# A seven-sweep graph kernel written out step by step, with one ring of loads, two sets of shared banks and its last sweep run inside the sixth

## What was changed

All steps are written out as straight code instead of loops on registers. One order of units, made by four functions, drives every engine. The loads go through one ring of eight unit buffers in that order; four more buffers (`extra`) keep five of sweep 1's diagonal blocks until their second use and hold the squares later on. The vectors are read by TensorE in place, with no staging copy. The shared accumulators exist twice, by odd and even strips, and are opened by the first real matmul instead of by a matmul with zeros. Of a sweep's diagonal blocks the last four are moved to the end of the sweep, around the posts of its last strip and of the next sweep's first. Sweep 7 has no loop of its own: its 28 blocks, called "lower", are run inside sweep 6, each as soon as its vector is there, and its diagonal blocks carry the identity, which GpSimd adds into the loaded unit. The row additions of strip 0's other blocks move from sweep 1 to the last strip of sweep 2, where the transposed pass loads them again.

```diff
-TURNED = (1, 2, 7)
+TURNED = (1, 2)
+RING = 8
+HELD = (0, 1, 2, 3, 7)
+def first_sweep(T, unit, post, turn, degrees):
+    def block(kind, s, u, units=range(NQ)):
+        for q in units:
+            unit(kind, 1, s, u, q)
+    for j in range(T - 1, 0, -1):
+        block("alone", 0, j)
+    turn(1, 0)
+    block("own", 0, 0)
+    for s in range(1, T):
+        rights = list(range(T - 1, s, -1))
+        lefts = list(range(s))
...
+        for n in range(max(len(rights), len(lefts))):
+            if n < len(rights):
+                block("alone", s, rights[n])
+            if n == 0:
+                degrees(s - 1)
+                if s - 1 in HELD:
+                    block("diag", s - 1, s - 1)
+            if n < len(lefts):
+                block("shared", s, lefts[n])
+        turn(1, s)
+        block("own", s, s)
+def between(T, k, unit, post, turn, degrees):
+    def some(d, units):
+        for q in units:
+            unit("diag", k, d, d, q)
+    some(T - 3, (0,))
+    post(k, T - 1)
+    some(T - 3, (1, 2, 3))
+    some(T - 2, (0, 1))
+    some(T - 1, range(NQ))
+    if k == 1:
+        turn(2, 0)
+    some(T - 2, (2, 3))
+    post(k + 1, 0)
+    if k == 1:
+        degrees(T - 1)
+    some(T - 4, range(NQ))
+def middle_sweep(T, k, unit, post, turn, degrees):
+    for s in range(1, T):
+        for u in range(s):
+            for q in range(NQ):
+                unit("shared", k, s, u, q)
+                if s > 1 and u == 0 and q == 0:
+                    post(k, s - 1)
...
+            if u == 0 and 3 <= s < T - 1:
+                for q in range(NQ):
+                    unit("diag", k, s - 3, s - 3, q)
...
+def last_sweeps(T, unit, post):
...
+    block("shared", 1, 0)
+    for s in range(2, T):
+        block("shared", s, 0, (0,))
+        post(6, s - 1)
+        block("shared", s, 0, (1, 2, 3))
+        for n in range(1, s):
+            block("shared", s, n)
+            if n == s - 1:
+                block("diag", s - 2, s - 2)
+            if s < T - 1 or n < s - 2:
+                block("lower", n - 1, s - 1)
+    block("lower", T - 4, T - 2, (0,))
+    post(6, T - 1)
+    block("lower", T - 4, T - 2, (1, 2, 3))
+    block("lower", T - 3, T - 2)
+    block("diag", T - 2, T - 2, (0, 1))
+    block("lower", 0, T - 1)
+    block("diag", T - 2, T - 2, (2, 3))
+    for r in range(1, T - 1):
+        block("lower", r, T - 1)
+        post(7, r - 1)
+    block("diag", T - 1, T - 1)
+    post(7, T - 2)
+    post(7, T - 1)
...
-        diag = sb("diag", [P, NQ, 2, SW])
-        tri = sb("tri", [P, NQ, 2, SW])
-        sq = sb("sq", [P, NQ, 2, SW])
+        ring = sb("ring", [P, RING, 2, SW])
+        extra = sb("extra", [P, NQ, 2, SW])
...
+        shared_ps = [ps(f"shared_ps{b}", [P, NI, BANK]) for b in range(2)]
+        sum_ps = [ps("sum_ps0", [P, BANK]), ps("sum_ps1", [P, BANK])]
...
+            for key in loads:
+                kind, k, s, u, q = key
+                row, col = (s, u) if k == 1 else (strip(k, s), strip(k, u))
+                slot, landed, _ = slot_of(key)
+                if is_kept(key):
+                    if kept_no[key] >= NQ:
+                        wait_for_slot(list(kept_no)[kept_no[key] - NQ])
+                elif ring_no[key] >= RING:
+                    wait_for_slot(ring_loads[ring_no[key] - RING])
+                sp.dma_start(slot.rearrange("p b i -> p (b i)"),
+                             adj[(row * T + col) * NQ + q]).then_inc(landed, 16)
...
+                for b in range(2):
+                    both = vecs[:, col * NT + 2 * q + b].rearrange("p g d -> p (g d)")
+                    flags = dict(start=opens and b == 0, stop=closes and b == 1,
+                                 skip_group_check=True)
...
+            first_sweep(T, unit, post, turn, degrees)
+            between(T, 1, unit, post, turn, degrees)
+            for k in range(2, 6):
+                middle_sweep(T, k, unit, post, turn, degrees)
+                between(T, k, unit, post, turn, degrees)
+            last_sweeps(T, unit, post)
```

More of the change, by code:

```diff
@@ new lines, in last_sweeps, with block @@
+def last_sweeps(T, unit, post):
+    def block(kind, s, u, units=range(NQ)):
+        for q in units:
+            unit(kind, 6, s, u, q)
+    block("shared", 1, 0)
[22 more added lines that the diff above has]
+    post(7, T - 1)
@@ L61, in graph_layers @@
     T = NTILES // NT
[L62 to L86, removed]
@@ L107, in diags_used, with strip, nothing @@
[L107 to L126, removed]
+    assert adj.shape[0] == T * T * NQ and T == 8
+    def strip(k, s):
+        return strip_of(k, s, T)
+    def nothing(*_):
+        pass
@@ new lines, in graph_layers, with note, done, block_done @@
+    units = []
+    def note(*key):
+        units.append(key)
+    first_sweep(T, note, nothing, nothing, nothing)
+    between(T, 1, note, nothing, nothing, nothing)
+    for k in range(2, 6):
+        middle_sweep(T, k, note, nothing, nothing, nothing)
+        between(T, k, note, nothing, nothing, nothing)
+    last_sweeps(T, note, nothing)
+    unit_no = {key: n for n, key in enumerate(units)}
+    assert len(unit_no) == len(units)
+    def done(key):
+        return unit_no[key] + 1
+    def block_done(kind, k, s, u):
+        return done((kind, k, s, u, NQ - 1))
@@ new lines, in is_kept, with is_summed @@
+    def is_kept(key):
+        return key[0] == "own" and key[2] in HELD
+    loads = [key for key in units if not (key[0] == "diag" and key[1] == 1 and key[2] in HELD)]
+    ring_loads = [key for key in loads if not is_kept(key)]
+    ring_no = {key: n for n, key in enumerate(ring_loads)}
+    kept_no = {key: n for n, key in enumerate(key for key in loads if is_kept(key))}
+    def is_summed(key):
+        kind, k, s, u, q = key
+        return (k == 1 and (kind == "own" or kind == "shared" or (kind == "alone" and s > 0))
+                or (kind, k, s) == ("shared", 2, T - 1))
@@ new lines, in is_squared, with only_squared @@
+    def is_squared(key):
+        kind, k = key[:2]
+        return (kind == "shared" and 3 <= k <= 6) or (kind == "diag" and k + 1 in BY_SQUARE)
+    def only_squared(key):
+        return is_squared(key) and not (key[0] == "shared" and key[1] in (3, 6))
+    square_no = {key: n for n, key in enumerate(key for key in units if is_squared(key))}
+    squares = list(square_no)
+    eye_no = {key: n for n, key in enumerate(
+        key for key in units if key[0] == "diag" and key[1] == 6)}
+    folds = [key[:4] for key in units if key[4] == NQ - 1 and key[0] in ("diag", "lower")]
@@ new lines, in graph_layers @@
+    fold_no = {key: n for n, key in enumerate(folds)}
+    opened = [key[:4] for key in units if key[4] == 0 and key[0] in ("diag", "lower")]
+    bank_of = {}
+    for n, key in enumerate(opened):
+        kind, k, s, u = key
+        if k == 6:
+            bank_of[key] = (n % 4 if (kind, u) == ("lower", T - 1) or u == T - 2 and (
+                kind == "diag" or s >= T - 4) or u == T - 1 else n % 2)
+        else:
+            bank_of[key] = {T - 1: 2, T - 2: 0, T - 3: 1, T - 4: 1}.get(s, s % 2) if k > 1 or s >= T - 4 else 1
@@ L128, in strips_before, with kept_before @@
+    before_in_bank = {}
+    in_bank = {}
+    for key in opened:
+        before_in_bank[key] = in_bank.get(bank_of[key])
+        in_bank[bank_of[key]] = key
+    def kept_before(k, s):
+        return (T - 1) * (k - 1) + s
     def strips_before(k, s):
         return T * (k - 1) + s
[L131 to L145, removed]
@@ L322, in _ @@
         def _(sp):
-            first = slice(FIRST_USED[0] * NT, (FIRST_USED[0] + 1) * NT)
+            first = slice((T - 1) * NT, T * NT)
             sp.dma_start(resid[:, first, :], x[:, first, :]).then_inc(x_loaded[0], 16)
[L326 to L332, removed]
-                        sp.wait_ge(rows_added, NQ * (row - T) + q + 1)
-                    after(sp, diag_used[q], used)
-                    sp.dma_start(diag[:, q].rearrange("p b i -> p (b i)"), adj[first + q]).then_inc(
-                        diag_landed[q], 16)
@@ L339, in load_t @@
-            def load_t(i, j, n, row, lag=0, slots=tri, landed=tri_landed, used=tri_used):
-                first = (i * T + j) * NQ
-                for q in range(NQ):
-                    computed(sp, adj[first + q], n)
-                    if row is not None:
-                        sp.wait_ge(rows_added, NQ * (row - lag) + q + 1)
-                    after(sp, used[q], n)
-                    sp.dma_start(slots[:, q].rearrange("p b i -> p (b i)"), adj[first + q]).then_inc(
-                        landed[q], 16)
@@ new lines, in copy_turned @@
+            def copy_turned(k, s):
+                other = D * (k % 2)
+                to = sum_sb[other:other + D, :].rearrange("p (c h j) -> p c h j", h=2, j=P)
+                n = turns_before(k, s)
+                act.wait_ge(turned, n + 1)
+                after(act, post_done, strips_before(k, s))
+                for h in range(2):
```

(228 more changed lines are left out.)

849 lines of the change are left out of this document (283 added, 566 removed).

## The program it belongs to

```python
h = relu(layernorm(x))
for k in range(2):                                   # layer 0
    h = tanh(concatenate([adj @ h, h], axis=1) @ W0[k])
x = x + h
h = relu(layernorm(x))                               # layer 1
x = x + F - B * h - R * sum(h * (adj @ h), axis=1)
h = relu(layernorm(x))                               # layer 2
for W, b in three pairs:
    h = ((adj * adj) @ h) @ W.T + b
x = x + h
h = relu(layernorm(x))                               # layer 3
deg = (adj + eye).sum(axis=1); dinv = deg ** -0.5
x = x + (dinv * ((adj + eye) @ (dinv * h))) @ W3
```

## The kernel as it stood

| | before |
|---|---|
| time, median of 3 | 3588.05 us (3582.34 to 3590.76) |
| span of the profiled execution | 3583.3 us |
| TensorE matmuls (PE) busy | 3395.6 us, 95% |
| VectorE (DVE) busy | 1125.2 us, 31% |
| ScalarE (ACT) busy | 1151.6 us, 32% |
| GpSimd (POOL) busy | 417.3 us, 12% |
| chain that ended last | PE 86%, DMA 7%, DVE 5%, issue 1% |
| read from HBM | 1122.47 MB, 314 GB/s over the span |
| mean granted TensorE clock | 0.977 |

### Profiler output for the unedited kernel

The page is one execution under the profiler, slowest core; times in us unless marked ns, Lnnn a source line. Parts: engine busy times, 40 slices in busy tenths (PEclk is TensorE's granted clock), DMA queues, the critical chain, the costliest instruction groups (busy, mean ns, idle before and its releaser), DMA issues.

```text
span 3583.3 us, 40584 instructions
## 1 busy us (share of the span) xinstructions
PE 3395.6 (95%) x12734; PEld 1410.3 (39%) x12734; DVE 1125.2 (31%) x1640; ACT 1151.6 (32%) x911; POOL 417.3 (12%) x598
## 2 busy tenths in 40 slices
PE   5899999998999998999999999999999899998877
PEld 1334444444444443333334444444444333333322
DVE  8888977665221115221121000110000411112000
ACT  5000000000000005565556555565555344451000
POOL 3222311101100000000000000000000000000000
PEclk9999999998999999999999999999999999999999
DMA  8898977874888886888878888688888588888998
GB/s 336 353 375 359 385 295 293 303 252 170 328 306 312 312 308 250 325 330 309 297 305 319 318 317 319 264 328 321 320 319 305 216 322 331 310 298 325 373 400 351
DMA packets 157030, 1125.09 MB, mean 314 GB/s; under 512 B 18624, under 2 KB 18880, under 8 KB 20160
## 3 DMA queue, kind: packets, MB, share of 16 engines
q1 hardware_dynamic: 153936, 1120.21, 81.3%
q10 hardware_dynamic: 3056, 4.42, 0.3%
HBM read 1122.47 MB, written 2.10 MB: 314 GB/s over the span
## 4 chain that ended last, share of the span: by engine, by line
PE 86%; DMA 7%; DVE 5%; issue 1%; POOL 0%; ACT 0%; SPq 0%; DVEq 0%; POOLq 0%; ACTq 0%
PE shared_ps L681 43%; PE shared_ps L671 22%; PE next_ps L616 9%; PE alone_ps L616 7%; DMA tri<-adj_units 5%; PE post_ps L708 3%; DVE scratch L1002 2%; PE turn_ps L647 2%; DMA sq<-adj_units 1%; PE shared_ps L603 0%; DMA diag<-adj_units 0%; DMA resid<-x_rows 0%; DVE alone_moved L941 0%; DVE sum_sb L943 0%; POOL stage L412 0%
## 5 line engine op out<-in xcount | busy, mean ns | idle before, releaser
L528 ACT ACTIVATE sq<-tri 128x2048 f32<-128x2048 f32 x448 | 850.4, 1908 | 724.3 <-DMA tri<-adj_units 431.5
L671 PE MATMUL shared_ps<-tri,stage 128*64 128x512 f32 x1792 | 785.5, 596 | 14.4 <-POOL stage L412 14.4
L681 PE MATMUL shared_ps<-tri,stage 128*128 128x512 f32 x1792 | 781.6, 597 | 6.8 <-POOL stage L412 6.8
L671 PE MATMUL shared_ps<-sq,stage 128*64 128x512 f32 x1792 | 785.5, 596 | 0.0
L681 PE MATMUL shared_ps<-sq,stage 128*128 128x512 f32 x1792 | 782.5, 598 | 2.3 <-POOL stage L412 2.3
L990 DVE TENSOR_TENSOR sum_sb<-shared_ps,partial 64x1024 f32<-64x1024 f32 x35 | 42.8, 1223 | 1667.9 <-PE shared_ps L603 1667.9
L681 PEld LDWEIGHTS shared_ps<-tri,stage 128*128 128x128 f32 x1792 | 337.2, 191 | 424.9 <-issue 417.0
L681 PEld LDWEIGHTS shared_ps<-sq,stage 128*128 128x128 f32 x1792 | 338.1, 191 | 421.4 <-issue 418.9
L412 POOL COPY stage<-vecs 128x512 f32 (+1 forms) x336 | 228.5, 680 | 1942.4 <-PE shared_ps L603 632.4
L671 PEld LDWEIGHTS shared_ps<-tri,stage 128*64 128x64 f32 x1792 | 241.9, 137 | 498.9 <-issue 483.5
L415 POOL COPY stage<-vecs 128x256 f32 (+1 forms) x224 | 162.7, 729 | 1170.2 <-PE alone_ps L616 287.0
(11 more groups left out here) (92 smaller groups left out, 1488.2 us busy)
## 6 DMA issues: line engine op xcount, KB each, us to landing
tri<-adj_units SPq DMA_DIRECT2D x784, 1024.0 KB, 4.9
diag<-adj_units SPq DMA_DIRECT2D x172, 1024.0 KB, 9.5
sq<-adj_units SPq DMA_DIRECT2D x112, 1024.0 KB, 7.5
out_rows<-sq ACTq DMA_DIRECT2D x8, 256.0 KB, 2.0
resid<-x_rows ACTq DMA_DIRECT2D x1, 1536.0 KB, 10.8
resid<-x_rows SPq DMA_DIRECT2D x1, 256.0 KB, 4.1
resid<-x_rows ACTq DMA_DIRECT2D x1, 256.0 KB, 4.5
w_top<-w_right ACTq DMA_DIRECT2D x2, 112.0 KB, 4.3
```

Of the source, the lines that this page charges most:

```text
L528: nc.scalar.activation(sq[:, q], src[:, q], ACT.Square).then_inc(squared[q], 1)
L671: of_a, of_w = [nc.tensor.matmul(shared_ps[g * D:(g + 1) * D, i, :], both[:, g * D:(g + 1) * D], src[:, q, b, cols], start=False, stop=Fal ...
L681: first = nc.tensor.matmul(shared_ps[:, i, :], both, src[:, q, b, cols], start=False, stop=False, skip_group_check=True)
```

## A guess before measuring

The prediction took TensorE to bound the kernel outside its ends and loads to bound sweep 7. About 3,270 us of TensorE work plus remaining waits at the start, strips, sweep boundaries and end summed to 3,390 us, range 3,340 to 3,480.

## Timing with the edit

Change in run time: -7.5%.

| | before | after |
|---|---|---|
| time, median | 3585.52 us (3582.34 to 3590.76) | 3315.32 us (3314.64 to 3318.09) |
| span of the profiled execution | 3583.3 us | 3312.9 us |
| TensorE matmuls (PE) busy | 3395.6 us, 95% | 3254.8 us, 98% |
| GpSimd (POOL) busy | 417.3 us | 29.3 us |
| read from HBM | 1122.47 MB, 314 GB/s | 1156.02 MB, 350 GB/s |

The ratio of after to before is 0.9247 (95% interval 0.9231 to 0.9262): 270 us, or 7.5%, less. 3,390 us had been forecast, and the range from 3,340 to 3,480 us does not hold the result.

What follows compares the result with a forecast made beforehand.

Steps and rivals of the forecast that it cites:

- TensorE as the limit between the ends: Outside the kernel's ends, TensorE was said to bind: a shared block every 13.99 us, a single block taking 7.01 us.
- the loads as the limit of sweep 7: In sweep 7 loads were said to bind: about 9.9 us a single block for 7 us of work.
- its sentence on them: Said sweep 7's 28 blocks now run between sweep 6's shared blocks, 20.9 us of TensorE for 19.8 us of loads a pair.
- the last single blocks: At the kernel's end, the last eleven single blocks in a row at load pace were put at about 25 us.
- the last post and store: At the very end of the kernel, the final post and store were put at 7 us.
- the matmul work: Whole kernel: 168 shared blocks (2,332 us), 112 single (785 us), 56 posts, 16 turns and degree sums, about 3,270 us.
- 120 us of waits left: Across the kernel, time beyond TensorE's work: the start, sweep 1's next strips, sweep boundaries, the end, low clock and unforeseen waits.
- The five sweep boundaries: Between sweeps, five boundaries were said to remain at about 6 us each.
- The 15 us for low clock and waits not foreseen: No one place in the kernel: an allowance of about 15 us for lower clock and unforeseen waits.
- a first strip at load pace: At the kernel's start, the first strip was said to run at load pace, about 28 us with the first landing.
- VectorE's row additions: In strips 1 and 2, four additions of about 2.3 us a block (9.3 us against 7) set the pace, about 15 us.
- The rival: Throughout, a hundred code fetches each stopping TensorE 4 us would give about 3,790 us; chance of slower 0.05.

## Looking back

### Why the direction was right and the time outside the range

**The main cause of the gain.** The kernel became 270 us faster because TensorE waits less and its matmuls take less time: in the profiled executions its idle time fell from 188 to 58 us and its busy time from 3,396 to 3,255 us. 166 us of the gain were put back piece by piece. Running 19 of sweep 7's 28 blocks inside sweep 6 is the largest part: with them behind sweep 6 again the kernel takes 3,373.0 us, 58 us more, and the DMA engines are full (share 0.99) from 3,085 to 3,365 us. With the diagonal blocks at the ends of sweeps 2 to 5 back in their old places it takes 44 us more, with a matmul of zeros behind every block again 27 us, with sweep 1's posts and turns ahead of the next strip's blocks instead of among them 25 us, and with strip 0's row additions back in sweep 1 12 us. All five put back together cost 167 us, so none of them hides another. The other 104 us are not told apart; 37 of them lie behind sweep 6's last post.

**Right: what bounds which stretch.** The prediction had TensorE as the limit between the ends and the loads as the limit of sweep 7, at 9.9 us for a block with 7 us of matmuls. With sweep 7 behind sweep 6 again, a block takes 9.9 us (19.9 us for two), and the 19 blocks that sweep 6 can take in (its sentence on them says all 28) lose 3 us each.

**Nearly right: the end.** The prediction had 25 us of waiting in the last single blocks and 7 us for the last post and store, 32 us together. In after the stretch behind sweep 6's last post takes 115.5 us, with 10.75 single blocks of 6.87 us and nine posts of 1.93 us in it, 91 us: 24 us are lost, 8 fewer.

**Wrong: the matmul work.** This step made most of the miss. The prediction counted 3,270 us of TensorE work, from 13.88 us for a shared block, 7.01 us for a single one and 1.9 us for a turn. In after the same work is 168 x 13.73 + 112 x 6.87 + 56 x 1.93 + 16 x 1.02 + 9 x 1.85, or 3,217 us (the last two terms are the turns and the degree sums): 53 us less. Of these the shared blocks hold 25 us, the single blocks 16, the turns 14 and the posts 4, while the degree sums take 6 more than was left for them. In sweeps 3 and 6, 13.88 us is how long one shared block's piece lasts with a matmul of zeros on either side, and holds the end of its last matmul, which overlaps the next block when nothing stands between. A single matmul here lasts 594 ns, while 64 of them, two at a time, take 13.73 us, one pair every 429 ns. So the zeros between two such blocks cost 0.25 us, while the prediction named 0.11 us and then still counted 13.88 us a block. The other 112 shared blocks, with matmuls of 128 columns, took 13.84 us from start to start in before already, and zeros cost about 0.1 us there. With only the zeros behind the blocks put back, the pieces in sweep 3 are 13.88 us long again and the kernel is 27 us slower. The turn was counted at before's 1.89 us; its 16 matmuls now go to the two column halves in turn and take 1.02 us.

**Wrong: what stays between the matmuls.** The prediction had 120 us of waits left; after has 96 us (3,313 less 3,217). The five sweep boundaries were put at 6 us each. In after the chain stays on TensorE through the end of a sweep, save 0.26 us, and sweeps 3, 4 and 5 take 458.9, 458.6 and 458.1 us with 454.8 us of work in them: 3 to 4 us lost a sweep. The 15 us for low clock and waits not foreseen were not needed outside the start: the granted clock is 1.00 from 860 us to 2,615 us, and 0.996 over all. The start went the other way: 28 us were forecast for a first strip at load pace, and 40 us are lost up to its post at 95.8 us. The loads do run at full pace there (DMA share 1.00, 402 GB/s), but of TensorE's waits 27 us ended with a vector from ScalarE or VectorE and 3 us with a load; the chain that ended last goes through the making of the vectors up to 57 us and through a load from 68 to 92 us; and the clock is 0.95.

**Right in size, the reason not shown: VectorE's row additions.** That they pace the two strips after the first was put at 15 us, and the first and last post of sweep 1 lie 655.9 us apart with 640 us of matmuls between them, 16 us lost, some 12 of them in those two strips. But from 96 to 184 us VectorE is busy for 78 of 88 us, and the DMA share is 1.00 at 412 GB/s, so the additions and the loads are not told apart. Putting 28 additions of 2.3 us back into the first strip was expected to cost 35 to 50 us, and cost 12: the post of that strip comes 11.9 us later, and the rest of the additions fit into VectorE's idle time.

**The rival did not come.** The strongest case against the change was the code. If the written-out program had stopped TensorE at every fetch of code, the time would have been about 3,790 us. The code queue moved 95 packets instead of 18, and TensorE was busy for 1,754.2 of the 1,755 us from 860 to 2,615 us.

### What to carry to other kernels

Take the cost of a small matmul between blocks from start to start, with and without it, and not from the length of its own piece or of the block's: pieces of pipelined matmuls overlap where nothing stands between them. Where one stage is short of loads and its neighbour is not, run them in one stretch, if the data allow it; here a single block's loads outlast its matmuls by 3 us (9.9 against 6.9), and a shared block's matmuls outlast its loads by 4 (13.7 against 9.9). And keep independent full blocks for the moments at which TensorE waits for a sum: that was worth 11 us at a sweep end, on average, and 3.6 us at a strip end. The granted clock did not fall there either: it is 1.00 around the sweep ends, and 0.86 to 0.96 with the blocks in their old places.

### What was not expected of the hardware

The price of a matmul of zeros with one moving column depends on what it follows: about 0.25 us behind matmuls of 64 columns when it has 128 itself, about 0.1 us when both have 128, and little behind single blocks. The Trainium skill's page "TensorEngine Tiling (Array Packing)", section Key Properties, which says that a change of tiling mode drains TensorE, fits these numbers.

At a strip end of before, where short matmuls and a wait followed each other, the granted clock was 0.79 over 16 us, although TensorE counted as busy for 15.4 of them; a post took 3.67 us there, and 1.89 us between full blocks at a clock of 1.00. A busy share does not show such a stretch, the clock beside it does.
